# Attention scores summed and subtracted on VectorE instead of TensorE, node tiles laid out by ScalarE

## What was changed

VectorE adds the two parts of the score in the edge x (step, head) layout (`edst` plus a strided read of the ring), does the leaky step there into `score_of`, and TensorE turns the result once; ScalarE copies it to SBUF as `scoret`. The wait for the gathered rows moves from TensorE to VectorE. VectorE subtracts the segment maxima from `scoret` in place, and TensorE turns that once instead of two matmuls. The matmul with `minus` becomes a small VectorE step, `lessen`, which waits for ScalarE's `fade`. ScalarE, at the end of each `upright`, copies eight 128x64 tiles of `sdst`, at addresses in registers, to `laid`, from which TensorE's `dot` now reads with fixed addresses. On VectorE `weigh(2p+1)` now stands between `score(k)` and `within_steps(k)`. The tiles `plain`, `minus` and `less` go.

```diff
@@ -1556,8 +1553,13 @@
                             if h == 0:
                                 a.wait_ge(s_near[n % 2].sem, s_near[n % 2].base + n // 2 * 16 + 16)
                             a.activation(flat, near[n % 2][:, h * 8 * P:(h + 1) * 8 * P], ACT.Abs, bias=minus_p[:]).then_inc(s_upright.sem, 1)
-                            a.wait_ge(s_upright.sem, s_upright.base + 2 * q + 1)
+                            a.wait_ge(s_upright.sem, s_upright.base + 3 * q + 1)
                             a.activation(flat, flat, ACT.Relu, bias=unit[:], scale=-1.0).then_inc(s_upright.sem, 1)
+                            node_of = [a.alloc_register(f"a_anode{q}_{j}") for j in range(8)]
+                            a.load(node_of, nrow[0:1, q * 8:q * 8 + 8])
+                            for j in range(8):
+                                m = a.copy(laid[h][:, j, :], sdst[:, a.snap(node_of[j], donate=True, min_val=0, max_val=NT - 1), :])
+                            m.then_inc(s_upright.sem, 1)
@@ -1582,9 +1584,7 @@
                                 soften(p)
                             if 0 <= k < NSB:
                                 a.wait_ge(s_cross.sem, cross(k, "sum"))
-                                if k:
-                                    a.wait_ge(s_chain.sem, chain(k - 1, "score"))
-                                a.copy(plain[:], ps[1][:, 0:P]).then_inc(s_plain.sem, 1)
+                                a.copy(scoret[:], ps[1][:, 0:P]).then_inc(s_turned.sem, 1)
                                 tables(k)
@@ -1603,23 +1603,20 @@
                                 a.copy(runs[:, 0, :, 0], ahead[:, :, SBS]).then_inc(s_carry.sem, 1)
                                 a.wait_ge(s_cross.sem, cross(k, "cols"))
                                 if k:
-                                    a.wait_ge(s_whole.sem, s_whole.base + 2 * k)
+                                    a.wait_ge(s_whole.sem, s_whole.base + 3 * k - 1)
...
 
                         def dot(q):
                             h = q % 2
-                            t.load(node_of, nrow[0:1, q * 8:q * 8 + 8])
-                            t.wait_ge(s_upright.sem, s_upright.base + 2 * q + 2)
+                            t.wait_ge(s_upright.sem, s_upright.base + 3 * q + 3)
                             if q >= 2:
                                 t.wait_ge(s_masked.sem, s_masked.base + q - 1)
                             for j in range(8):
-                                tile = t.snap(node_of[j], min_val=0, max_val=NT - 1)
-                                m = t.matmul(ps[2 + h][:, j * 64:(j + 1) * 64], hott[h][:, j, :], sdst[:, tile, :],
+                                m = t.matmul(ps[2 + h][:, j * 64:(j + 1) * 64], hott[h][:, j, :], laid[h][:, j, :],
                                              start=True, stop=True)
...
                         for k in range(-1, NSB + 1):
                             p, f = k - 1, k + 1
                             if p >= 0:
-                                t.wait_ge(s_whole.sem, s_whole.base + 2 * p + 2)
                                 if p:
                                     t.wait_ge(s_soft.sem, s_soft.base + 2 * p)
-                                t.matmul(ps[0][:, 0:P], scoret[:], ident[:], start=True, stop=False)
-                                t.matmul(ps[0][:, 0:P], seg[1][:], less[:], start=False, stop=True).then_inc(s_cross.sem, 1)
+                                t.wait_ge(s_whole.sem, s_whole.base + 3 * p + 3)
+                                t.transpose(ps[0][:, 0:P], scoret[:], ident[:]).then_inc(s_cross.sem, 1)
                             if 0 <= k < NSB:
-                                for h in range(2):
-                                    half = 2 * (k % RB) + h
-                                    t.wait_ge(s_row[half].sem, s_row[half].base + 128 * (k // RB + 1))
-                                t.wait_ge(s_picked.sem, s_picked.base + 2 * k + 2)
                                 if k:
                                     t.wait_ge(s_cols.sem, s_cols.base + k)
-                                t.matmul(ps[1][:, 0:P], ring[:, slots(k), :, HD].rearrange("p j h -> p (j h)"), ident[:], start=True, stop=False)
-                                t.matmul(ps[1][:, 0:P], edst[k % 2][:].rearrange("p j h -> p (j h)"), ident[:],
-                                         start=False, stop=True).then_inc(s_cross.sem, 1)
+                                t.wait_ge(s_chain.sem, chain(k, "score"))
+                                t.transpose(ps[1][:, 0:P], score_of[:].rearrange("p j h -> p (j h)"), ident[:]).then_inc(s_cross.sem, 1)
                             if p >= 0:
                                 message(2 * p)
...
                             if p >= 0:
                                 message(2 * p + 1)
                             if 0 <= k < NSB:
-                                t.wait_ge(s_fade.sem, s_fade.base + k + 1)
+                                t.wait_ge(s_chain.sem, chain(k, "less"))
                                 t.wait_ge(s_hot.sem, s_hot.base + 2 * k + 1)
-                                t.matmul(ps[7][:, P:P + HEADS], hot[k % 2][0:1, 0, :], fade[:], start=True, stop=False)
-                                t.matmul(ps[7][:, P:P + HEADS], hot[k % 2][0:1, 0, :], minus[:], start=False, stop=True)
+                                t.matmul(ps[7][:, P:P + HEADS], hot[k % 2][0:1, 0, :], fade[:], start=True, stop=True)
                                 t.transpose(ps[1][:, 3 * P:3 * P + 1], left[:].rearrange("a j h -> a (j h)"), ident[0:1, 0:1])
                                 t.transpose(ps[1][:, 3 * P + 1:3 * P + 2], right[:].rearrange("a j h -> a (j h)"),
...
                         def score(n):
-                            v.wait_ge(s_plain.sem, s_plain.base + n + 1)
+                            for h in range(2):
+                                half = 2 * (n % RB) + h
+                                v.wait_ge(s_row[half].sem, s_row[half].base + 128 * (n // RB + 1))
+                            v.wait_ge(s_picked.sem, s_picked.base + 2 * n + 2)
+                            v.tensor_tensor(edst[n % 2][:], edst[n % 2][:], ring[:, slots(n), :, HD], ALU.add).then_inc(s_chain.sem, 1)
                             if n:
-                                v.wait_ge(s_cross.sem, cross(n - 1, "diff"))
-                            v.scalar_tensor_tensor(scoret[:], ps[1][:, 0:P], 0.2, plain[:], ALU.mult, ALU.max).then_inc(s_chain.sem, 1)
+                                v.wait_ge(s_cross.sem, cross(n - 1, "sum"))
+                            v.wait_ge(s_chain.sem, chain(n, "whole"))
+                            v.scalar_tensor_tensor(score_of[:], edst[n % 2][:], 0.2, edst[n % 2][:], ALU.mult, ALU.max).then_inc(s_chain.sem, 1)
 
                         def within_steps(n):
                             v.wait_ge(s_links[n % 3].sem, s_links[n % 3].base + n // 3 * 16 + 16)
-                            v.wait_ge(s_chain.sem, chain(n, "score"))
+                            v.wait_ge(s_turned.sem, s_turned.base + n + 1)
                             v.tensor_tensor_scan(seg[0][:], sameb[n % 3][:, 0:P], scoret[:], 0.0, ALU.mult, ALU.max).then_inc(s_chain.sem, 1)
...
                         def whole_segments(n):
                             v.wait_ge(s_cols.sem, s_cols.base + n + 1)
                             v.tensor_tensor_scan(seg[0][:], sameb[n % 3][:, 0:P], seg[1][:], cols[:, 0:1], ALU.mult, ALU.max).then_inc(s_whole.sem, 1)
-                            v.wait_ge(s_whole.sem, s_whole.base + 2 * n + 1)
+                            v.wait_ge(s_whole.sem, s_whole.base + 3 * n + 1)
                             v.tensor_tensor_scan(seg[1][:, ::-1], sameb[n % 3][:, 1:LINK][:, ::-1], seg[0][:, ::-1], cols[:, 1:2],
                                                  ALU.mult, ALU.max).then_inc(s_whole.sem, 1)
+                            v.wait_ge(s_whole.sem, s_whole.base + 3 * n + 2)
+                            v.tensor_tensor(scoret[:], scoret[:], seg[1][:], ALU.subtract).then_inc(s_whole.sem, 1)
+
+                        def lessen(n):
+                            v.wait_ge(s_fade.sem, s_fade.base + n + 1)
+                            v.tensor_scalar(fade[:], fade[:], -1.0, None, ALU.add).then_inc(s_chain.sem, 1)
@@ -1814,10 +1815,10 @@
                                 weigh(2 * p)
                             if 0 <= k < NSB:
                                 score(k)
-                                within_steps(k)
                             if p >= 0:
                                 weigh(2 * p + 1)
                             if 0 <= k < NSB:
+                                within_steps(k)
                                 build(2 * k)
                             if p >= 0:
                                 rescale(p)
@@ -1825,6 +1826,7 @@
                             if 0 <= k < NSB:
                                 across_steps(k)
                                 build(2 * k + 1)
+                                lessen(k)
```

(24 more changed lines are left out.)

## The computation

```python
h_all = jnp.einsum('nf,rof->rno', x, W).reshape(r, n, h, d)      # 8 types, 8 heads
h_src = h_all[edge_type, src]
h_dst = h_all[edge_type, dst]
scores = jnp.einsum('ehd,hd->eh', h_src, attn_src) + jnp.einsum('ehd,hd->eh', h_dst, attn_dst)
scores = jnp.where(scores > 0, scores, 0.2 * scores)
amax = jnp.maximum(jax.ops.segment_max(scores, dst, num_segments=n), 0.0)
w = jnp.exp(scores - amax[dst])
denom = jax.ops.segment_sum(w, dst, num_segments=n) + 1e-12
w = w / denom[dst]
out = jax.ops.segment_sum(h_src * w[..., None], dst, num_segments=n)
```

## The kernel as it stood

| | before |
|---|---|
| time, median of 3 | 4587.7 us |
| profiled execution, its time | 4581.55 us |
| profiled execution, its span | 4579.8 us |
| PE busy in the span | 2795.7 us (61%) |
| DVE busy in the span | 2124.8 us (46%) |
| ACT busy in the span | 981.0 us (21%) |
| POOL busy in the span | 2594.8 us (57%) |
| from 3500 to 3600 us: PE, DVE, ACT, POOL busy | 80.85, 79.99, 32.75, 75.75 us |
| granted clock there | 0.85 |

### Its profile

The page is one execution under the profiler, slowest core; times in us unless marked ns, Lnnn a source line. Parts: engine busy times, 40 slices in busy tenths (PEclk is TensorE's granted clock), DMA queues, the critical chain, the costliest instruction groups (busy, mean ns, idle before and its releaser), DMA issues. The chain is left out here.

```text
span 4579.8 us, 48169 instructions
## 1 busy us (share of the span) xinstructions
PE 2795.7 (61%) x12639; PEld 2216.7 (48%) x12639; DVE 2124.8 (46%) x3794; ACT 981.0 (21%) x2015; POOL 2594.8 (57%) x2731
## 2 busy tenths in 40 slices
PE   5333334343333433435558899967878788858998
PEld 4333333333333333334447644446666666646665
DVE  8422222224222222224635344457777777764444
ACT  2110101111001111112323322223333333314222
POOL 6577777776777777774520142067777777741000
PEclk9655666655655555666679999978888888876999
DMA  3422222222222222223233365344444444430000
GB/s 105 105 53 53 53 53 53 53 53 72 53 53 53 53 53 53 53 53 94 74 118 104 106 216 193 161 148 139 136 138 140 134 139 140 138 106 21 16 16 24
DMA packets 200817, 409.81 MB, mean 89 GB/s; under 512 B 51763, under 2 KB 125123, under 8 KB 193636
## 3 DMA queue, kind: packets, MB, share of 16 engines
q0 software_dynamic: 102016, 246.46, 20.1%
q1 hardware_dynamic: 84868, 153.14, 9.6%
q10 hardware_dynamic: 13664, 6.91, 0.7%
HBM read 305.56 MB, written 104.44 MB: 90 GB/s over the span
## 5 line engine op out<-in xcount | busy, mean ns | idle before, releaser
L640 POOL DMA_INDIRECT ring<-t_gcn,idx x1564 | 1477.2, 944 | 531.7 <-issue 476.0
L697 PE MATMUL psum<-ring,big 128*128 x3328 | 757.3, 419 | 1236.0 <-SPq L648 1222.2
L697 PEld LDWEIGHTS psum<-ring,big 128*128 128x128 f32 x3328 | 705.2, 322 | 1288.1 <-issue 1288.0
L1521 POOL DMA_INDIRECT xs_ring<-t_msg,idx x832 | 799.0, 960 | 380.5 <-issue 253.2
L719 DVE TENSOR_TENSOR big<-big,psum 128x1024 f32 x208 | 254.0, 1221 | 1449.5 <-PE psum L697 1448.8
L667 ACT COPY psum<-zero_sum 128x1024 f32<-128x1024 f32 x208 | 211.0, 1015 | 1761.5 <-DVE big L719 1744.1
L1644 PE MATMUL psum<-xs_ring,a_hot 128*128 128x264 f32 x1456 | 409.2, 441 | 0.0
L1644 PEld LDWEIGHTS psum<-xs_ring,a_hot 128*128 128x128 f32 x1456 | 331.7, 228 | 75.5
L1409 PE MATMUL psum<-big,a_xnt 128*128 128x512 f32 x784 | 354.1, 595 | 0.5 <-ACT a_xnt L1381 0.5
L1314 POOL DMA_INDIRECT a_back<-t_y,m_addr x98 | 98.1, 1001 | 437.4 <-POOLq L1118 279.6
L217 DVE TENSOR_TENSOR big<-dloc,psum 128x1024 f32<-128x1024 f32 x208 | 252.3, 1214 | 6.4 <-PEq L622 3.8
(11 more groups left out here) (407 smaller groups left out, 4247.0 us busy)
## 6 DMA issues: line engine op xcount, KB each, us to landing
t_msg<-a_rows SPq DMA_DIRECT2D x49, 1056.0 KB, 3.9
a_near<-t_near SPq DMA_DIRECT2D x52, 512.0 KB, 4.5
ring<-t_gcn,idx POOLq DMA_INDIRECT x1564, 2.5
m_xin<-t_tok SPq DMA_DIRECT2D x105, 128.0 KB, 2.1
t_y<-m_yb SPq DMA_DIRECT2D x105, 128.0 KB, 2.0
xs_ring<-t_msg,idx POOLq DMA_INDIRECT x832
xs_ring<-in_x SPq DMA_DIRECT2D x7, 896.0 KB, 11.3
t_xs<-xs_ring SPq DMA_DIRECT2D x7, 896.0 KB, 6.4
```

Of the source, the lines that this page charges most:

```text
L640: g.indirect_dma_start(out=ring[:, p % HALF_RING * 8 + j, :], out_offset=None, in_=t_gcn[conv], in_offset=bass.IndirectOffsetOnAxis(ap=idx ...
L697: m = t.matmul(sums(q)[:, to[j], :], hot[q % 2][:, j, :], ring[:, at[j], :], start=False, stop=j == 7, skip_group_check=True)
L1521: g.indirect_dma_start(out=ring[:, slot, :, :].rearrange("p h c -> p (h c)"), out_offset=None, in_=t_msg, in_offset=bass.IndirectOffsetOnA ...
```

## Measured

About level: a run takes 0.44% more time than it did.

The changed kernel takes 4608.2 us (median of 8, 4605.99 to 4611.27) against 4588.6 us for the kernel before (median of 8, 4586.78 to 4590.14): a ratio of 1.0044 with a 95% interval of 1.0033 to 1.0055, so 19.6 us slower. Its profiled execution took 4604.94 us, with a span of 4603.1 us.

A forecast was written before the change was run, and what follows sets the result against it. GpSimd's gathers bound the kernel at 20.2 us a round; 18.8 + 1.3 + 1.1 + 0.15 - about 0.3 = 21.05 us exceeds that by 0.8, 43 us over 51 rounds, the tail gaining about 0.6: 4627 us, range 4586 to 4652.

The forecast's parts named there:

- a second loop: Attention loop: message(2p), adds, scans, picks, weigh(2p) and next message(2p), nearly filling the gathers' 20.2 us a round.
- the side of the outcome: Whole kernel: slower by over 0.2%, given a chance of 0.68.
- What it had to spare: Second loop against the gathers: about 1.0 us in the round shown, taken as 1.4 us by the longer mean wait.
- hidden waits: Second loop: the subtraction's added 0.3 us partly hides in a wait for the dots; about 0.3 us taken off.
- The score between weighing and message: Between weigh(2p) and message(2p): two VectorE steps of 0.29 us and one turn with its start, 1.3 us in all.
- Lessen's wait for ScalarE's fade: VectorE waits 1.1 us for a fade ending near 3523.8 behind ScalarE's copies, plus lessen's own 0.15 us.
- the eight copies: ScalarE ahead of the fade: eight tiles, each under 0.265 us, some 1.9 us.
- The free length of 18.8 us: Second loop's length before the change, with 1.4 us to spare under 20.2 us; the terms raise it to 21.05 us.
- The strongest way to the other side: Second loop stays under 20.2 us as ScalarE's copies overlap or messages run faster: 4587 us; within 0.2% had chance 0.26.
- Its other form: Messages run at the higher clock so often that the second loop stays under 20.2 us: 4587 us; within 0.2%: 0.26.

## Afterwards

### Why the prediction was right, and where it missed

The main cause of the loss is that the new score path closes a loop that takes longer than the gathers. Before, GpSimd's 832 gathers set the pace of the attention, one batch (a round) in about 20.2 us, and TensorE summed the scores while it waited for their rows. Now the messages of one batch, the adds, the scans and the weighing on VectorE, the score's two steps on VectorE behind the weighing, the turn on TensorE and the next messages follow each other in a ring, and TensorE's wait ahead of the turn (231.9 us) ends with VectorE, which itself waits for rows only 9.8 us in the loop. With the score's sum and leaky step put back on the old path, and everything else of the change kept, the kernel took 4581.95 us beside 4586.2 us for the kernel before; with the score alone changed it took 4596.2 us; with all of it 4608.2 beside 4588.6 us.

That the gathers paced the kernel and that everything else had to fit under 20.2 us was right: before, and with the score put back, GpSimd was never stopped by another engine and TensorE waited for rows in every round, and the matmuls that the change took away shortened nothing.

That a second loop stood close behind the gathers was right, and so was the side of the outcome. What it had to spare was read from one round, 1.0 us from the end of `weigh(2p)` to `message(2p)`, and raised to 1.4; in the kernel before this stretch runs from 0.70 to 2.46 us, 1.74 in the middle. The forecast was 4627 us with a round of 21.05 us; the round was 20.72 us in the mean and the time 4608.2, so the cost was 20 us and not 39. The sum has two slips of its own: it takes off 0.3 us of hidden waits without adding the 0.3 us of the subtraction that they were to hide, and 43 us more than 4587.7 less 0.6 is 4630 us and not 4627. The terms:

- The score between weighing and message was put at 1.3 us and is 1.94. VectorE's add, with its strided read, takes 0.38 us and not 0.29 (the subtraction, an add of the same shape without the stride, takes 0.29), and the turn with its start, put at some 0.7 us, takes 1.10 us to the message's first instruction, with 0.15 us from VectorE's end to the turn ahead of it. The load of eight registers for the messages' branch had been hidden behind two matmuls; behind one turn it stands open as 0.65 us of issue. With the load moved ahead of the wait it fell to nothing (34.6 to 0.2 us over the loop).
- Lessen's wait for ScalarE's fade was put at 1.1 us and is 0.27 (13.8 us in 52 rounds). I gave the eight copies 1.9 us; they overlap, 0.237 us long each but all eight done in 1.25 us. This is the term that was furthest off: from the end of `message(2p)` to the end of the next `weigh(2p)` pass 12.75 us in the kernel before and 13.03 us in the changed one (medians), so the subtraction and lessen with its wait add 0.28 us together, where the forecast had about 1.25.
- The free length of 18.8 us was taken as a fixed number, to which terms are added. This step failed as a way of reckoning, not only in size. In the kernel before, `message(2p)`, the first half of a batch's messages, takes anything from 4.97 to 6.60 us, longer from round to round and then suddenly short again. TensorE is idle for 3 to 4.5 us ahead of it, the granted clock falls to half, and it rises again in the middle of the message, at a moment that has no fixed distance from the message's start: in one round of the changed kernel 3.3 us after it, in one with the register load put earlier 4.8 us. In every round of the kernel before and of the changed one the message's length is 3.77 to 3.80 us plus half of that time. When VectorE hands over the score sooner, the message starts sooner and runs longer at 1.2 GHz. The full change, the full change with the early load, the score alone, and the score alone with the early load have messages of 5.51, 6.16, 5.77 and 6.42 us (medians), and all four have a median round of 20.47 to 20.50 us. They cost 20, 10, 10 and 14 us. So the part of the cost that all four share doesn't follow the length of the new path: once the gathers no longer hold the loop, it settles at 20.48 us instead of 20.2. Why it comes back to just this value no run here shows.

With the measured sizes the forecast's own sum would have come out right: 12.75 us and a median message of 5.77, then 1.94 and 0.28, make 20.7 us, the measured mean. That would have been luck. The same sum gives 20.1 us with the early load, and less than the gathers' 20.2 for the score alone with it; both ran at 20.49 us in the mean.

In numbers: over 51 rounds the changed kernel is 24.3 us longer. In the kernel before 50 rounds take 20.17 us in the mean, and the last takes 23.95, because TensorE waits 8.04 us for the last rows. Rounds at 20.48 us in place of 20.17 cost 15.6 us over 50 rounds, the last round gives 3.5 us back, and the 20 rounds over 20.55 us add 12.7; some shorter rounds make up the rest. The longest of them have messages of 7.01 to 7.05 us, with more of their work at half clock. They all but vanish when VectorE or TensorE is quicker (with the score alone the longest round after the first few is 20.57 us, with the early load 20.83), and this is where the subtraction, lessen and the late register load do cost something. That is read from the traces. Where the settled rounds first fall out of step can be seen: in the 29th and 30th round VectorE's adds behind the second half of the messages start 0.35 us later, with nothing that the profile shows to wait for. These are the adds in the 28th, 29th and 30th round:

```profile
3596.17 1.00 DVE L1799 TENSOR_TENSOR big<-big,psum 128x264 f32 x2 [0.28 <-issue]
...
3616.99 1.00 DVE L1799 TENSOR_TENSOR big<-big,psum 128x264 f32 x2 [0.64 <-issue]
...
3639.35 1.00 DVE L1799 TENSOR_TENSOR big<-big,psum 128x264 f32 x2 [0.63 <-issue]
```

From the end of the message to the end of `weigh(2p)` these two rounds take 13.4 us, and those from the 32nd to the 42nd 13.2, in place of 13.03; the rounds over 22 us are the 30th, 35th and 40th. The kernel with the early load has the same two late adds in the same rounds and takes 20.83 and 20.69 us there. What makes the issue longer was not found, and no run was made for it.

The strongest way to the other side was that ScalarE's copies overlap so well that the loop stays under 20.2 us. The copies did overlap, and it didn't help: the score path alone is enough. Its other form, that messages run at the higher clock so often that the loop stays under 20.2 us, didn't come about: every `message(2p)` of the changed kernel began at half clock. But it names the right place, since with the message at full clock a round took 18.85 us when eleven matmuls without use were put ahead of the score's turn to keep TensorE busy.

The Trainium skill (TensorE: Matmul & The Clock Gate, section "HAM oscillation — how this bites in real kernels") tells of a kernel in which every tile starts at the low clock because TensorE waits for data ahead of it. This trace agrees: in the rounds of the changed kernel behind the first the granted clock is 0.50 at the start of `message(2p)`, behind a wait of 4.2 to 4.6 us, and 1.00 in `message(2p+1)`, which follows without such a gap and takes 3.28 us for 14 matmuls that take 4.2 to 5.9 us in `message(2p)`. The same page of the Trainium skill (section "What's actually happening") says that the chip's watch over TensorE's activity runs freely and isn't restarted by the kernel; the runs agree, since the rise came 3.3 us after the message's start in one kernel and 4.8 us in another, and 2.3 to 5.7 us after it within the kernel before.

### What to carry to other kernels

When an engine's wait hides behind a paced transfer, trace the ring of work that would pace the kernel if the transfer were instant, and how much that ring has to spare: work moved into it is free up to there and not beyond, and a wait of TensorE of 4 us a round is not 4 us of slack. If the ring holds a stretch of TensorE's work that begins behind an idle gap, look first whether that stretch's length varies from round to round, since it can swallow a saving whole and durations then don't add. Issue time that an earlier instruction had covered comes to light when that instruction is made shorter.

### What the runs showed of the hardware that was not expected

- Four kernels whose rings differ by up to 0.65 us of TensorE issue and two steps of VectorE ran at a median round of 20.47 to 20.50 us, with the length of the message as the part that gave way (5.51 to 6.42 us), by half of the time that it ran at the low clock. Even with the idle gap partly filled, rounds of 18.85 and 22.03 us stood side by side, 20.44 us in the mean.
- A load of eight registers ahead of a branch on TensorE costs 0.65 us of issue a round (34.6 us in 52) behind a turn of 0.45 us; with the two turns of the kernel before in front of it, the way from the first turn's start to the message took 1.16 us, hardly more than with one turn (1.10).
- Eight ScalarE copies of 128x64 fp32 with addresses from registers took 1.25 us together, at 0.237 us each, so their starts are about 0.15 us apart.
